# GAT kernel: ScalarE's order in a step, GpSimd's order of gathers, and one stored row for sources without in-edges

### What is the reference?

```python
# network 0, one head; self loops are added
h = x @ W; e = leaky_relu((h @ a_src)[src] + (h @ a_dst)[dst], 0.2)
alpha = softmax of e over the edges of each dst
out = segment_sum(h[src] * alpha[:, None], dst) + b          # relu between its two layers
# network 1: no self loops, 8 heads in its first layer, elu between its two layers
x = layernorm(x + net0(x)); x = layernorm(x + net1(x))
```

### Which lines change?

Four edits. ScalarE makes the high part of item g + 1 at the start of step g, ahead of the small normalisation steps and of the evacuation. On GpSimd the gather of an item's residual rows (`xrow`) is issued a step later than the gathers of its edges. K stores one row of its tile, where 18 whole tiles were stored, and h4 gets fewer rows. VectorE makes a second list of row numbers, `idx_h`, for D, which sends every source without in-edges to that one row and the padding to the row behind it.

```diff
@@ -79,6 +79,7 @@
 L2, T2 = SPANS[1]
 C0, J1 = 19, 69
 NSRC = (J1 - C0) * P
+NH4 = (T1 - C0) * P
 SRC0 = C0 * P
 RW = 776
 WW = 784
@@ -216,7 +217,7 @@
         if "q" in it.no:
             b = it.buf["q"]
             it.due["hrow_free"] = 16 * stored[b]
-            stored[b] += J1 - T1 if it.kind == "K" else 0 if it.narrow else 1
+            stored[b] += 0 if it.narrow else 1
             it.due["stored"] = (b, 16 * stored[b])
             plan.stored_after[it.kind] = [16 * n for n in stored]
         if it.kind == "B" and not it.plain:
@@ -311,7 +312,9 @@
         far_mask = sb("far_mask", [P, T1, NR + 1])
         pairs = sb("pairs", [P, NCOL, 2], I32)
         idx_q = sb("idx_q", [P, NCOL], I32)
+        idx_h = sb("idx_h", [P, NCOL], I32)
         far_f = sb("far_f", [P, NCOL])
+        last_f = sb("last_f", [P, NCOL])
         perm = sb("perm", [P, NTILE], I32)
         perm_out = sb("perm_out", [P, NTILE], I32)
         e_dst8 = sb("f_e_dst8", [P, T2 - L2, 8])
@@ -476,8 +479,10 @@
                     else:
                         sp.wait_ge(s["evac_dve"], 2 * it.no["evac_dve"] + 2)
                     b, w = it.buf["q"], width_of(it)
-                    for t in (range(T1, J1) if it.kind == "K" else (it.tile,)):
-                        sp.dma_start(tile_rows(table_of(it), t, w), hrow[b][:, 0:w]).then_inc(s_store[b], 16)
+                    if it.kind == "K":
+                        sp.dma_start(net.h4[NH4:NH4 + 1, 0:w], hrow[b][0:1, 0:w]).then_inc(s_store[b], 16)
+                    else:
+                        sp.dma_start(tile_rows(table_of(it), it.tile, w), hrow[b][:, 0:w]).then_inc(s_store[b], 16)
                 it = item(g + 2)
                 if it is not None and it.kind == "B" and not it.plain:
                     sp.wait_ge(s["x1"], it.no["ln"] + 1)
@@ -490,7 +495,7 @@
                     sp.wait_ge(s["evac_dve"], 4 * NTILE)
                     sp.dma_start(bias[1][:, 0:D], bcast(net.b[2], 0, P)).then_inc(s["bias1"], 16)
                     sp.wait_ge(s["bias0"], 32)
-                    sp.dma_start(net.h4[NSRC:NSRC + 1, :], bias[0][0:1, 0:D + 2]).then_inc(s["pads"], 16)
+                    sp.dma_start(net.h4[NH4 + 1:NH4 + 2, :], bias[0][0:1, 0:D + 2]).then_inc(s["pads"], 16)
                 for u, w in ((1, 1), (2, 2), (3, 3)):
                     if g == {1: 6, 2: at[id(first["A"])] + 2, 3: plan.dots_of_3 - 7}[u]:
                         sp.wait_ge(s["used"], 6 * u)
@@ -575,12 +580,6 @@
                                                  in_offset=bass.IndirectOffsetOnAxis(ap=perm[:, it.tile:it.tile + 1], axis=0)).then_inc(s_slot[slot], 16)
                     gather_rows(it, net.h1, lambda c: pairs[:, c, 0:1], D + 1, 1)
                 if it is not None and it.kind == "B":
-                    xrow_free(pool, it)
-                    if it.no["xr"] < NTILE + 3:
-                        pool.wait_ge(s["used"], 24)
-                    b = it.buf["xr"]
-                    nc.gpsimd.indirect_dma_start(out=xrow[b][:, :], out_offset=None, in_=ext["xp"],
-                                                 in_offset=bass.IndirectOffsetOnAxis(ap=perm[:, it.tile:it.tile + 1], axis=0)).then_inc(s_xg[b], 16)
                     if not it.plain:
                         all_stored(pool, done_after["A"])
                         slots_free(pool, it)
@@ -596,7 +595,15 @@
                         all_stored(pool, done_after["C"])
                         pool.wait_ge(s["pads"], 64)
                     slots_free(pool, it)
-                    gather_rows(it, net.h4, lambda c: idx_q[:, c:c + 1], D + 1, 0)
+                    gather_rows(it, net.h4, lambda c: idx_h[:, c:c + 1], D + 1, 0)
+                it = item(g + 6)
+                if it is not None and it.kind == "B":
+                    xrow_free(pool, it)
+                    if it.no["xr"] < NTILE + 3:
+                        pool.wait_ge(s["used"], 24)
+                    b = it.buf["xr"]
+                    nc.gpsimd.indirect_dma_start(out=xrow[b][:, :], out_offset=None, in_=ext["xp"],
+                                                 in_offset=bass.IndirectOffsetOnAxis(ap=perm[:, it.tile:it.tile + 1], axis=0)).then_inc(s_xg[b], 16)
                 it = item(g + 2)
                 if it is not None and it.kind == "D":
                     pool.wait_ge(s["x1"], it.no["ln"] + 1)
@@ -710,6 +717,9 @@
                     high_parts(seq[c // 2])
             att_high(0)
             for g in range(-1, hi_step):
+                it = item(g + 1)
+                if it is not None and it.projects and g >= 1:
+                    high_parts(it)
                 some = []
                 it = item(g + 3)
                 if it is not None and "ln" in it.no:
@@ -724,9 +734,6 @@
                 if it is not None and it.kind == "B" and it.projects:
                     evacuate(it, 1)
                 deviations(some, 1)
-                it = item(g + 1)
-                if it is not None and "q" in it.no and g >= 1:
-                    high_parts(it)
                 for k in range(2, 6):
                     deviations(some, k)
                 it = item(g + 3)
@@ -1260,7 +1267,10 @@
                 if g == at[id(first["A"])] + 12:
                     dve.wait_ge(s["p_rows"], 16 * NCOL)
                     link("p_dve", nc.vector.tensor_scalar(far_f[:, :], pairs[:, :, 1], float(-SRC0), 0.0, ALU.add, ALU.max))
-                    nc.vector.tensor_scalar(idx_q[:, :], far_f[:, :], float(NSRC), None, ALU.min).then_inc(s["p_far"], 1)
+                    nc.vector.tensor_scalar(idx_q[:, :], far_f[:, :], float(NSRC), None, ALU.min)
+                    link("p_dve", nc.vector.tensor_scalar(last_f[:, :], far_f[:, :], float(NSRC), None, ALU.is_ge))
+                    nc.vector.scalar_tensor_tensor(out=idx_h[:, :], in0=far_f[:, :], scalar=float(NH4), in1=last_f[:, :], op0=ALU.min,
+                                                   op1=ALU.add).then_inc(s["p_far"], 1)
                 if g in plan.split:
                     w, c = plan.split[g]
                     weight_low(w, c)
@@ -2243,7 +2253,7 @@
         net.flag = ctx.enter_context(nc.sbuf_tensor("flag", [1, 1], I32))
         net.psum = ctx.enter_context(nc.psum_tensor("psum", [P, 8, OB], F32))
         net.h1, net.h2 = dram("h1", [NP + 1, D + 2]), dram("h2", [NP + 1, D + 2])
-        net.h3, net.h4 = dram("h3", [NSRC + 1, D + 8]), dram("h4", [NSRC + 1, D + 2])
+        net.h3, net.h4 = dram("h3", [NSRC + 1, D + 8]), dram("h4", [NH4 + 2, D + 2])
         net.x1t = dram("x1", [T1 * P, D])
         net.pos_t = dram("positions", [P * (NTILE + 1), 1], I32)
         net.perm_t = dram("order", [NP, 3], I32)
```

### What does the profiler show before the change?

How to read it: one execution, slowest core, us unless ns; L and a number is a source line. 1 busy time by engine, 2 the same in 40 slices (tenths; PEclk the granted TensorE clock), 3 DMA queues, 4 the chain that set the end, 5 groups by cost and what they waited for, 6 DMA issues and landing times.

```text
span 2299.4 us, 29762 instructions
## 1 busy us (share of the span) xinstructions
PE 1781.9 (77%) x10226; PEld 1756.7 (76%) x10226; DVE 1524.8 (66%) x3493; ACT 741.5 (32%) x1920; POOL 865.1 (38%) x845
## 2 busy tenths in 40 slices
PE   5789999999889999999988985995424989860000
PEld 5789999999889999999988985995423989860000
DVE  5654433332479977743477877777758889976996
ACT  1001111111112111111256653555534333334664
POOL 0017776740343434400033352232424332116774
PEclk9899999999999999999999997998666989955555
DMA  4338743443677766742467786877787555439995
GB/s 146 90 92 152 141 125 126 125 129 100 213 222 246 232 210 213 227 140 81 124 216 267 252 299 211 282 267 253 234 283 253 167 173 158 127 93 315 346 359 213
DMA packets 135751, 454.02 MB, mean 197 GB/s; under 512 B 26340, under 2 KB 26357, under 8 KB 135592
## 3 DMA queue, kind: packets, MB, share of 16 engines
q0 software_dynamic: 54944, 231.30, 32.9%
q1 hardware_dynamic: 79640, 217.99, 28.8%
q10 hardware_dynamic: 1008, 2.75, 0.3%
HBM read 299.06 MB, written 152.90 MB: 197 GB/s over the span
## 4 chain that ended last, share of the span: by engine, by line
PE 54%; DVE 26%; DMA 6%; ACT 5%; issue 4%; POOL 3%; SPq 1%; DVEq 0%; POOLq 0%
PE psum L820 50%; DVE acc L1024 6%; DMA ring<-h,pairs 4%; PE psum L797 3%; DVE acc L1022 3%; DVE st L1031 2%; POOL ring L563 2%; DVE t_lo L889 2%; DVE st L1032 2%; DVE ring L1006 1%; ACT xone L737 1%; DVE one_b L1117 1%; DVE mv L1034 1%; DMA out<-wide,perm_out 1%; ACT t_hi L650 1%
## 5 line engine op out<-in xcount | busy, mean ns | idle before, releaser
L820 PE MATMUL psum<-w_hi,t_hi 128*128 128x384 f32 (+3 forms) x2988 | 1048.1, 351 | 122.2 <-DVE t_lo L889 88.9
L820 PE MATMUL psum<-w_lo,t_hi 128*128 128x384 f32 (+3 forms) x2988 | 1029.6, 345 | 0.0
L820 PE MATMUL psum<-w_hi,t_lo 128*128 128x384 f32 (+3 forms) x2988 | 1026.2, 343 | 0.0
L820 PEld LDWEIGHTS psum<-w_hi,t_hi 128*128 128x128 f32 x2988 | 587.1, 196 | 130.6 <-DVE t_lo L889 94.4
L820 PEld LDWEIGHTS psum<-w_lo,t_hi 128*128 128x128 f32 x2988 | 587.7, 197 | 0.0
L820 PEld LDWEIGHTS psum<-w_hi,t_lo 128*128 128x128 f32 x2988 | 587.3, 197 | 0.0
L906 DVE TENSOR_TENSOR hrow<-psum,bias 128x384 f32<-128x384 f32 x382 | 211.0, 556 | 460.3 <-PE psum L820 459.5
L650 ACT ACTIVATE t_hi<-psum 128x384 fp32r<-128x384 f32 x356 | 154.7, 488 | 493.8 <-PE psum L820 469.4
L563 POOL DMA_INDIRECT ring<-h,idx_q x169 | 190.4, 1127 | 227.5 <-DVE acc L1010 113.6
L582 POOL DMA_INDIRECT xrow<-in_xp,perm x79 | 75.4, 954 | 488.3 <-DVE acc L1024 236.8
L1024 DVE SCALAR_TENSOR_TENSOR acc<-ring,al,acc 128x768 f32<-128x768 f32 x219 | 223.4, 1020 | 7.7
(11 more groups left out here) (178 smaller groups left out, 1745.0 us busy)
## 6 DMA issues: line engine op xcount, KB each, us to landing
h<-hrow SPq DMA_DIRECT2D x208, 385.0 KB, 5.0
ring<-h SPq DMA_DIRECT2D x79, 385.0 KB, 6.6
xrow<-in_xt SPq DMA_DIRECT2D x76, 384.0 KB, 3.9
x<-xone SPq DMA_DIRECT2D x51, 384.0 KB, 6.3
xrow<-x SPq DMA_DIRECT2D x51, 384.0 KB, 6.3
h<-hrow SPq DMA_DIRECT2D x50, 388.0 KB, 4.9
raw<-in_L_gnn_W SPq DMA_DIRECT2D x18, 384.0 KB, 6.7
ring<-h,pairs POOLq DMA_INDIRECT x180, 6.5
```

The source lines that it names most:

```text
L820: ins = nc.tensor.matmul(ps_h[q % 2][:, half, c0:c1], a_[q % 2][:, k, :], b_[i][:, k, half * HC + c0:half * HC + c1], start=start, stop=stop)
```

### How fast was the old version?

| | |
|---|---|
| median of 3 runs | 2301.5 us (2299.07 to 2304.39) |
| the profiled execution: its own time, its span | 2301.05 us, 2299.4 us |
| TensorE busy | 1781.9 us (77%), granted clock 0.877 |
| VectorE, ScalarE, GpSimd busy | 1524.8, 741.5, 865.1 us |
| moved by DMA | 454.02 MB, mean 197 GB/s |
| the chain that ended last | TensorE 54%, VectorE 26%, DMA 6%, ScalarE 5% |

### What was predicted before the run?

In the B stretch it took TensorE as busy about 42 us of 50, VectorE about as long, the chain hopping between VectorE, ScalarE and transfers. 2301.5 less 15, 8 and 23 gave about 2256 us, range 2225 to 2296.

### Faster or slower?

Change in run time: -3.8%.

The changed kernel takes 2212.67 us (median of 4 runs, 2210.84 to 2215.3) against 2300.56 us before: a ratio of 0.9616, 95% interval 0.96 to 0.9633. The profiled execution has a span of 2213.6 us and a granted clock of 0.889.

A forecast was written before the change was run, and what follows sets the result against it.

The forecast's parts named there:

- The high part: Second layer (B items): with the high part made first, VectorE's wait before t_lo should vanish; 15 us kept.
- One handover: Second layer: VectorE waits 1.25 us, from 1302.85 to 1304.10 us, before t_lo, while ScalarE makes the high part.
- The first cut: Second layer: the 1.25 us wait counted for half of the 56 projecting items, which would make 35 us.
- The second cut: Second layer: 35 us lowered to 15, as TensorE is near full and normalisation now starts behind the high part.
- the uncut 35 us: Second layer: saving if the high part's wait vanished in half of the 56 projecting items, before lowering to 15 us.
- GpSimd's order: Residual gather waits 192.3 us for aggregates, edge gathers behind it; freed they land earlier, mostly slack; 8 us kept.
- The stored row: At K: the own-row load stands behind 18 stores of 6.9 MB, 27 to 19 us; 23 us taken, nearly all kept.
- The way to a slower kernel: Layer D: if repeated reads of one row are slower and its 200 us grow over a quarter, about 2315 us; slower 0.10.

### Why was the prediction wrong in size and right in direction?

The change gained 88 us, and the forecast was 46, as the sum of three terms: 15 for the high part, 8 for the order of the gathers, 23 for the stored row. Measured, with the row store changed alone and then each order on top of it, they are 31.5 us for the high part, 27.6 for the gathers and 21.8 for the row, and the two orders together give 65.0 us. So the mechanisms were right, and two terms of the sum were too small. The main cause is idle time of VectorE in the second layer (the B items), in two handovers: for the high part of an item's values, which ScalarE makes and VectorE needs for the low part, and for the rows of edges that GpSimd gathers. With only the row store changed the B stretch took 516.3 us, with all of the change 451.2 us, and VectorE's busy time in it hardly moved (390.4 and 386.6 us).

**The high part, forecast 15 us, was cut down twice without a row that bears on it.** The mechanism held: ScalarE could make the high part of an item only after VectorE had ended the moments of a later item, and after an evacuation, and VectorE's next work was the low part, which needs the high part. One handover was read rightly as 1.25 us. The first cut took it for half of the 56 projecting items, 35 us; VectorE's waits show it in nearly all of them, 63.9 us in 55 waits. The second cut went from 35 to 15 us, because TensorE is near full, at 42 us of 50. But TensorE stood idle for 112.5 us of the 518.4 us of B, 79.5 of them for low parts, and its 42 us were partly run at a lowered clock (0.93). That limit is real but lies further on: in the changed kernel TensorE is busy for 50.00 us of 50 in two windows of B, and its products are 36.7% of B's chain, where they were 5.2%. With the high part late and all else new, VectorE waits 65.6 us for high parts and the kernel takes 2250.0 us; with it first, 27.2 us in 24 waits and 2212.7 us. Put between the moments' wait and the evacuation, the kernel takes 2230.4 us, so about half of the cost is the wait for the moments and half is the work behind which the high part stood. That the uncut 35 us lies near the measured 31.5 is luck: 56.2 us of this wait went, and 24.6 us came back in the other one, as told below.

**GpSimd's order, forecast 8 us, was sized on the wrong engine.** The forecast took GpSimd's 192.3 us of waiting ahead of the residual gather and called most of it slack. GpSimd's wait says how long it stood, not whether anyone missed what came after. That is read from the waits of VectorE: it stood 27.3 us, in 7 waits of up to 13.5 us, at the line that needs the gathered edge rows. With the row store and the new gather order, but the high part late, this wait is 4.5 us, and the order has gained 27.6 us. Why the edges were late: the residual gather stood ahead of them and waited for one of three buffers, released by the aggregate three items back. With the old order but a fourth buffer, B takes 460.4 us in place of 483.0, against 451.2 with the new order; and with the residual gather behind the edges but in the same step the kernel is as fast as the change (2213.9 us), so it is the order within the item that counts.

**The two terms add, and a little more.** Removing one wait can make the other show more: with the high part first and the old gather order, VectorE's idle time at the line that needs the gathered rows grew from 29.2 to 53.8 us while that for high parts fell from 63.9 to 7.7. The difference, 56.2 less 24.6, is 31.6 us, and that edit gained 31.5. With both orders new the two waits fall from 93.1 to 36.3 us, by 56.8, against 23.0 and 31.6 for one at a time. That is 2.2 of the 6 us by which 65.0 exceeds the sum of the two gains; the rest was not traced. TensorE's clock may have a share: its busy time for the same B products fell from 405.9 us at a granted clock of 0.87 to 390.2 us at 0.91, between levels of 1.2 and 2.4 GHz, while its waits for low parts fell from 79.5 to 34.9 us. The Trainium skill says in "TensorE: Matmul & The Clock Gate", Part 1, that the gate sets the clock by how busy TensorE has been recently; the trace agrees, with 0.87 and 0.91. How much of the 65 us is the clock's was not separated.

**The stored row, forecast 23 us, measured 21.8.** The eighteen stores held SyncE's queue for 15.84 us, from 1696.10 us on. The load that the next item needed stood behind them and then took 14.67 us to land, and VectorE stood idle for it for 22.5 us, in one wait. With one row that wait is gone, and the stretch from the last B evacuation to layer C falls from 81.3 to 59.8 us, 50 of them busy on VectorE. The forecast took bytes over rate, and that came out near the wait because nothing else could go on: from 1712 to 1730 us TensorE was not busy at all and VectorE for 1.15 us, with the DMA engines full (353 GB/s). The Trainium skill states in "DMA: Bandwidth & Descriptors", section "Queues, rings and completion order", that each DMA engine consumes the descriptors of a ring in order; that fits the load behind the stores landing in 14.67 us where the median of such loads is 6.6 us.

**The way to a slower kernel did not come.** In D, the last layer, all edges from sources without in-edges now read one row. These are at least some 2,200 of the 11,520 rows that D's 90 gathers of 128 rows read (an estimate: 18 tiles of 128 sources, each the source of one edge or more). D takes 270.4 us to the end against 269.4 before. Over equal cuts of it the bytes (70.9 MB) and the rate (333 and 331 GB/s) are nearly the same, and so is the time from issue to landing of a gather (before, 2062 to 2275 us, and after, 1975 to 2189 us):

```profile
ring<-h,idx_q POOLq DMA_INDIRECT x84, 6.7
...
ring<-h,idx_h POOLq DMA_INDIRECT x84, 6.9
```

### What carries over to other kernels?

Size a reordering by the waits of the engine that sets the pace of the stretch, one line for each thing it waits for, and not by how full another engine looks nor by how long the reordered engine stood. How full another engine is says where the gain will end, and that is read from its idle time. In a step that is run in program order, put first what another engine will want next, ahead of anything that waits for that same engine. On a queue, put what is prefetched deep ahead of what waits for a scarce buffer.

### What did the runs show of the hardware that was not expected?

Many gathered rows read from one row of memory did not lengthen D, nor slow its gathers by more than 0.3 us: a gather landed 6.7 us after its issue (median) when those reads went to 18 tiles of rows, 6.9 us in the changed kernel and 7.0 us with the row store changed alone. D's scatters took 217.5, 218.5 and 218.6 us in these three. And TensorE's granted clock in B went with the gaps: in windows of 50 us of the changed kernel it was 1.00 where TensorE was busy for all 50.00 us, 0.80 where it was busy for 36.22 us, and 0.67 where it was busy for 22.56 us.
